# Value projection as three F32R products of split operands, with the reads of the residual rearranged around it

### What is the reference?

```python
def rat_read(res, W, gamma, beta, num_outputs):
    x = res.reshape(b, l, H, C)                      # H = 512, C = 4
    y = jnp.einsum('blhc,hoc->bloh', x, W)           # three outputs of 512 each
    mu = y.mean(-1, keepdims=True)
    var = y.var(-1, keepdims=True)
    yn = (y - mu) * jax.lax.rsqrt(var + EPS)
    return (yn * gamma + beta).reshape(b, l, num_outputs * H)

def attention(qkv_in, qkv_w, pos):
    q, k, v = jnp.split(qkv_in, 3, axis=-1)
    q = jnp.einsum('bli,oi->blo', q, qkv_w[0])       # then RoPE
    k = jnp.einsum('bli,oi->blo', k, qkv_w[1])       # then RoPE
    v = jnp.einsum('bli,oi->blo', v, qkv_w[2])       # 512 x 512 weight, float32
    ...                                              # causal softmax attention
```

### What was edited?

The values are made from operands split in two F32R parts: y's chunks 8 to 11 are written twice by ScalarE from PSUM (rounded to F32R, and in float32), GpSimd subtracts to get the low part, and the weight of v is split in the same way once, in block 0. Each of the 16 products of a block becomes three F32R matmuls (high x high, high x low, low x high). VectorE no longer takes out chunks 9 and 11 of the turn. The last read of a block stands at step 8 instead of 9; ScalarE's y stands one step behind its read; a tile's moments of x are taken at the step of the tile before; ScalarE's rounding of the last RoPE pair stands at step 9 instead of 7; the values have one staging tile instead of two; loads of x stand before the stores of the split q and k at the same step.

```diff
-        p_v = [sb(f"p_v{i}", [P, TB, H]) for i in range(2)]
+        p_v = sb("p_v", [P, TB, H])
...
-        READ_AT = {3 * t: (t, 0) for t in range(TB)} | {3 * t + 1: (t, 1) for t in range(TB)}
+        READ_AT, Y_AT = {0: 0, 3: 1, 6: 2, 8: 3}, {1: 0, 4: 1, 7: 2, 10: 3}
+        MOMENTS_AT = {0: 1, 3: 2, 6: 3, 10: 4}
+        def moments_at(blk, step):
+            tiles = [0] if (blk, step) == (0, 0) else []
+            tiles += [MOMENTS_AT[step]] if step in MOMENTS_AT else []
+            return [i for i in ((blk + 1) * TB + t for t in tiles) if i < NT]
+        def read_at(blk, step, table):
+            return [(blk + 1) * TB + table[step]] if blk + 1 < NBLK and step in table else []
...
# TensorE, values
                 for q in range(TB):
-                    pe.wait_ge(wkv_loaded, 16)
+                    pe.wait_ge(wvhi_ready, HCH)
+                    pe.wait_ge(wvlo_ready, HCH)
                     pe.wait_ge(emptied[4 + q], v_before(blk))
                     for ic in range(HCH):
-                        k = 2 * HCH + ic
-                        pe.wait_ge(emptied[4 + k % 4], turn1_before(blk, k) + 1)
-                        m = nc.tensor.matmul(ps[:, 4 + q, :], yT[:, k, P * q:P * q + P], wq[:, k, :],
-                                             start=(ic == 0), stop=(ic == HCH - 1))
+                        pe.wait_ge(yvhi_ready, HCH * blk + ic + 1)
+                        pe.wait_ge(yvlo_ready, HCH * blk + ic + 1)
+                        for j, (yh, wh) in enumerate(((yv_hi, wv_hi), (yv_hi, wv_lo), (yv_lo, wv_hi))):
+                            m = nc.tensor.matmul(ps[:, 4 + q, :], yh[:, ic, P * q:P * q + P], wh[:, ic, :],
+                                                 start=(ic == 0 and j == 0), stop=(ic == HCH - 1 and j == 2))
...
# VectorE, turn
-                for k in range(1, RD1 * HCH, 2):
+                for k in range(1, 2 * HCH, 2):
...
# VectorE and GpSimd, the steps
-                    if blk + 1 < NBLK and step in READ_AT:
-                        t, part = READ_AT[step]
-                        (read_b if part else read_a)((blk + 1) * TB + t)
+                    for i in moments_at(blk, step):
+                        read_a(i)
+                    for i in read_at(blk, step, READ_AT):
+                        read_b(i)
...
# ScalarE, turn
-                for k in range(0, RD1 * HCH, 2):
+                for k in range(0, 2 * HCH, 2):
...
+                for ic in range(HCH):
+                    k = 2 * HCH + ic
+                    act.wait_ge(turn1_mm, 12 * blk + k + 1)
+                    S.activation(yv_hi[:, ic, :], ps[:, 4 + ic, :], ACT.Identity, bias=bet1[:, k:k + 1],
+                                 scale=gam1[:, k:k + 1]).then_inc(yvhi_ready, 1)
+                    S.activation(yv[:, ic, :], ps[:, 4 + ic, :], ACT.Identity, bias=bet1[:, k:k + 1],
+                                 scale=gam1[:, k:k + 1]).then_inc(emptied[4 + ic], 1)
+                if blk == 0:
+                    for ic in range(HCH):
+                        act.wait_ge(wkv_loaded, 32)
+                        S.activation(wv_hi[:, ic, :], wv[:, ic, :], ACT.Copy).then_inc(wvhi_ready, 1)
...
# ScalarE, the steps
-                    if step < 8 and step % 2:
+                    if step in (1, 3, 5):
                         round_rope(blk, step // 2)
                     if step >= 8:
                         values(blk, step - 8)
-                    if blk + 1 < NBLK and step in READ_AT and READ_AT[step][1]:
-                        read_b((blk + 1) * TB + READ_AT[step][0])
+                    if step == 9:
+                        round_rope(blk, 3)
+                    for i in read_at(blk, step, Y_AT):
+                        read_b(i)
...
# GpSimd, ahead of a block's steps
+            def lower(blk):
+                for ic in range(HCH):
+                    pool.wait_ge(emptied[4 + ic], turn1_before(blk, 2 * HCH + ic) + 1)
+                    pool.wait_ge(yvhi_ready, HCH * blk + ic + 1)
+                    G.tensor_tensor(yv_lo[:, ic, :], yv[:, ic, :], yv_hi[:, ic, :].bitcast(F32),
+                                    ALU.subtract).then_inc(yvlo_ready, 1)
...
+                lower(blk)
+                if blk == 0:
+                    for ic in range(HCH):
+                        pool.wait_ge(wvhi_ready, ic + 1)
+                        G.tensor_tensor(wv_lo[:, ic, :], wv[:, ic, :], wv_hi[:, ic, :].bitcast(F32),
+                                        ALU.subtract).then_inc(wvlo_ready, 1)
...
# SyncE
+                    for i in read_at(blk, step, READ_AT):
+                        if i + 2 < NT:
+                            load(i + 2)
                     if step < 8 and step % 2:
                         store_qk(blk, step // 2)
-                    if blk + 1 < NBLK and step in READ_AT and READ_AT[step][1]:
-                        i = (blk + 1) * TB + READ_AT[step][0] + 2
-                        if i < NT:
-                            load(i)
```

More of the change, by code:

```diff
@@ L272, in program @@
         negm1 = sb("p_negmean", [P, NT])
-        XR, YR = 2, 6
+        XR, YR = 2, 5
         p_x = [sb(f"p_x{i}", [P, D]) for i in range(XR)]
@@ L278, in program @@
         reads_end = place[0]
-        wq = sb("p_wqkv", [P, 3 * HCH, H])
+        wq = sb("p_wqk", [P, 2 * HCH, H])
+        wv_hi = sb("p_wv_hi", [P, HCH, H], F32R)
+        wv_place = place[0]
+        wv = sb("p_wv", [P, HCH, H])
+        place[0] = wv_place
+        wv_lo = sb("p_wv_lo", [P, HCH, H], F32R)
         read1 = sb("p_read1", [P, DCH, RD1, HPC])
@@ L284, in program @@
         tab = [sb(f"p_cos_sin{i}", [P, 2, BLK]) for i in range(2)]
-        yT = sb("p_yT", [P, RD1 * HCH, BLK])
-        rt = sb("p_rope", [P, 2, 4, BLK])
+        yT = sb("p_yT", [P, 2 * HCH, BLK])
+        yv_hi = sb("p_yvT_hi", [P, HCH, BLK], F32R)
+        yv_place = place[0]
+        yv = sb("p_yvT", [P, HCH, BLK])
+        place[0] = yv_place
+        yv_lo = sb("p_yvT_lo", [P, HCH, BLK], F32R)
+        rt_place = place[0]
+        rt = sb("p_rope", [P, 2, 4, BLK])
+        rt_end, place[0] = place[0], rt_place
+        posi = sb("p_pos_i", [P, T // 8], I32)
+        ang = sb("p_angle", [P, T // 8])
+        kk = sb("p_turns", [P, T // 8])
+        sn = sb("p_sine", [P, 2, T // 8])
+        assert place[0] <= rt_end
+        place[0] = rt_end
         hi = sb("p_rope_hi", [P, 2, 2, BLK], F32R)
         lo = sb("p_rope_lo", [P, 2, 2, BLK], F32R)
-        p_v = [sb(f"p_v{i}", [P, TB, H]) for i in range(2)]
+        p_v = sb("p_v", [P, TB, H])
         p_st = sb("p_stats", [P, 2, 4, 6])
@@ L297, in program @@
         ones1 = sb("p_ones", [P, P])
-        posi = sb("p_pos_i", [P, T // 8], I32)
         invf = sb("p_inv_freq", [P, 1])
         cf = sb("p_causal_f32", [P, P])
-        ang = sb("p_angle", [P, T // 8])
-        kk = sb("p_turns", [P, T // 8])
-        sn = sb("p_sine", [P, 2, T // 8])
         place[0] = keep
@@ L309, in program @@
         ks = [sb(f"a_k{i}", [P, L], F32R) for i in range(NS)]
-        a_v = [sb(f"a_v{i}", [P, TPB, P]) for i in range(VR)]
+        a_v = [sb(f"a_v{i}", [P, TPB, P]) for i in range(VR - 1)]
         assert place[0] <= reads_end
+        a_v.append(sb(f"a_v{VR - 1}", [P, TPB, P]))
         a_p = [sb(f"a_p{i}", [P, L]) for i in range(PR)]
@@ L451, in program @@
             sem(n) for n in ("qk_mm", "v_mm", "rotated", "hi_ready", "lo_ready"))
-        split_stored, v_stored = sems("split_stored", 2), sems("v_stored", 2)
+        split_stored, v_stored = sems("split_stored", 2), sem("v_stored")
+        wvhi_ready, wvlo_ready = sem("wvhi_ready"), sem("wvlo_ready")
+        yvhi_ready, yvlo_ready = sem("yvhi_ready"), sem("yvlo_ready")
         slot_loaded, v_loaded = sems("slot_loaded", NS), sems("v_loaded", 3)
@@ L556, in qkv @@
                     if w:
-                        pe.wait_ge(wkv_loaded, 16)
+                        pe.wait_ge(wkv_loaded, 32)
                     for ic in range(HCH):
@@ L581, in project_pe @@
                 for step, _ in enumerate(qkv(blk)):
-                    if blk + 1 < NBLK and step in READ_AT and READ_AT[step][1] == 0 and (blk, step) != (0, 0):
-                        read((blk + 1) * TB + READ_AT[step][0])
+                    for i in read_at(blk, step, READ_AT):
+                        if i > TB:
+                            read(i)
                 if blk + 1 < NBLK:
@@ L749, in project_act @@
             S.preload_act_table_set(ACT_SET)
-            spare = p_v[0][:, :, :].rearrange("p a b -> p (a b)")
+            spare = p_v[:, :, :].rearrange("p a b -> p (a b)")
             def total(i):
@@ L795, in values @@
                 act.wait_ge(v_mm, 4 * blk + q + 1)
-                act.wait_ge(v_stored[blk % 2], 16 * (blk // 2))
-                S.activation(p_v[blk % 2][:, q, :], ps[:, 4 + q, :], ACT.Copy).then_inc(emptied[4 + q], 1)
+                act.wait_ge(v_stored, 16 * blk)
```

(17 more changed lines are left out.)

### What does the profiler show before the change?

One profiled execution on the slowest core, in us unless ns is written; L12 is line 12 of the kernel. 1 busy time (PEld: TensorE's weight loads), 2 busy tenths in 40 slices (PEclk: granted clock), 3 DMA queues, 4 the chain that ended last, 5 costly groups with the idle time before them and its releaser, 6 DMA issues.

```text
span 1669.2 us, 24979 instructions
## 1 busy us (share of the span) xinstructions
PE 1545.9 (93%) x9430; PEld 1159.3 (69%) x9430; DVE 1142.0 (68%) x1790; ACT 906.8 (54%) x1672; POOL 337.0 (20%) x327
## 2 busy tenths in 40 slices
PE   7999999999999985799999999799999999999976
PEld 6565555666666653678898777697778788875554
DVE  7877754888888866753473685874786864636776
ACT  5334235888888864555543656553557724552443
POOL 1434435555434500020002000012000002000001
PEclk8999999999999996799999999999999999999997
DMA  9658567999987735367677765567665656656632
GB/s 359 218 195 309 179 170 232 275 292 281 269 222 206 214 129 204 114 237 238 209 225 236 246 227 202 173 234 237 236 243 200 230 189 223 223 186 210 222 147 101
DMA packets 129624, 364.81 MB, mean 219 GB/s; under 512 B 15968, under 2 KB 45280, under 8 KB 114144
## 3 DMA queue, kind: packets, MB, share of 16 engines
q1 hardware_dynamic: 129216, 363.08, 67.1%
q10 hardware_dynamic: 288, 0.13, 0.0%
HBM read 277.04 MB, written 86.11 MB: 218 GB/s over the span
## 4 chain that ended last, share of the span: by engine, by line
PE 76%; DVE 13%; ACT 6%; issue 3%; DMA 2%; POOL 0%; SPq 0%; DVEq 0%; ACTq 0%
PE ps L1654 21%; PE ps L1666 8%; PE ps L561 7%; PE ps L1054 5%; PE ps L1041 4%; PE ps L1077 4%; PE ps L1566 4%; PE ps L1679 4%; PE ps L1597 3%; ACT a_p L1156 3%; PE ps L1551 3%; PE ps L1612 3%; PE ps L520 3%; PE ps L1624 2%; PE ps L533 1%
## 5 line engine op out<-in xcount | busy, mean ns | idle before, releaser
L1654 PE MATMUL ps<-m_y_split,m_win 128*128 128x512 f32 x1536 | 376.0, 398 | 2.9 <-issue 2.9
L1654 PEld LDWEIGHTS ps<-m_y_split,m_win 128*128 128x128 f32 x1536 | 285.1, 189 | 64.5 <-issue 7.5
L1098 DVE TENSOR_REDUCE a_negmax<-ps 128x1 f32<-128x640 f32 (+7 forms) x176 | 180.6, 1026 | 59.6 <-PE ps L1044 58.8
L1156 ACT ACTIVATE a_p<-ps,a_negmax 128x128 f32<-128x128 f32 (+7 forms) x256 | 188.6, 750 | 29.2 <-DVE a_negmax L1098 26.8
L1666 PE MATMUL ps<-m_wods,m_y_split 128*128 128x316 f32 x768 | 178.2, 321 | 3.0 <-DVE m_hT L1854 2.6
L1892 ACT ACTIVATE m_turned<-ps 128x512 f32<-128x512 f32 x128 | 75.1, 594 | 162.6 <-PE ps L1551 148.6
L1054 PE MATMUL ps<-ident,a_p 128*128 128x128 f32 x1152 | 157.6, 275 | 1.4 <-DVE a_pT L1111 1.2
L1041 PE MATMUL ps<-a_k,a_q 128*128 128x512 f32 (+3 forms) x384 | 123.9, 402 | 16.2 <-ACT a_p L1156 14.3
L1666 PEld LDWEIGHTS ps<-m_wods,m_y_split 128*128 128x128 f32 x768 | 127.7, 191 | 7.9 <-issue 3.9
L1054 PEld LDWEIGHTS ps<-ident,a_p 128*128 128x128 f32 x1152 | 123.7, 142 | 3.4 <-DVE a_pT L1111 1.9
L2039 POOL TENSOR_TENSOR m_scale<-m_scale,mhalf 128x2 f32<-128x2 f32 x16 | 12.0, 747 | 538.3 <-DVE m_scale L1790 538.3
(11 more groups left out here) (219 smaller groups left out, 2925.9 us busy)
## 6 DMA issues: line engine op xcount, KB each, us to landing
m_win<-mlp_in_split SPq DMA_DIRECT2D x128, 512.0 KB, 4.3
m_wods<-mlp_out_split SPq DMA_DIRECT2D x96, 316.0 KB, 3.3
m_wod<-in_wod1T SPq DMA_DIRECT2D x64, 316.0 KB, 2.9
p_xT<-in_xT SPq DMA_DIRECT2D x16, 1024.0 KB, 9.1
p_x<-in_x SPq DMA_DIRECT2D x16, 1024.0 KB, 10.5
a_q<-qk_split SPq DMA_DIRECT2D x64, 256.0 KB, 7.1
a_k<-qk_split SPq DMA_DIRECT2D x128, 128.0 KB, 7.2
mlp_in_split<-a_w_two SPq DMA_DIRECT2D x32, 512.0 KB, 5.8
```

The costliest lines, as they stand in the source:

```text
L1098: V.tensor_reduce(negmax[:, n % 4, 0:len(units[n][3])], by_head(n, score_banks(n)), AX_X, ALU.max, negate=True).then_inc(max_ready, 1)
L1156: m = S.activation(dst[:, j, :], src[:, j, :], ACT.Exp, bias=negmax[:, n % 4, j:j + 1], accum_out=rsum[:, si % 2, q * 4 + hh:q * 4 + hh + 1])
L1654: m = nc.tensor.matmul(bank_of("m", blk, step), win[s][:, wl, ic, :], y[k], start=(ic == 0 and p3 == 0), stop=(ic == HCH - 1 and p3 == 2))
```

### How long did it take before?

| | before |
|---|---|
| median of 3 runs, us | 1674.62 (1673.56 to 1676.0) |
| profiled execution: its own time, its span, us | 1670.99, 1669.2 |
| granted TensorE clock, mean of the span | 0.968 |
| busy over the span, us | PE 1545.9, VectorE 1142.0, ScalarE 906.8, GpSimd 337.0 |
| busy in the stretch 40 to 240 us, us | PE 195.8, VectorE 149.3, ScalarE 68.2, GpSimd 77.9 |
| granted clock in that stretch | 1.00 |
| PE idle before q, k and value products (L561, L571), us | 0.0 |
| PE idle before the transposes L533, us, 20 to 270 us | 4.2 (ScalarE's copy of the values 2.1, ScalarE's yT 1.4, ScalarE's y 0.7) |
| PE idle before the reads L520, us, 20 to 270 us | 3.6, all for the transfer of xT |
| the weights' second transfer (k and v, 2 MB) | issued at 28.25 us, 13.4 us to landing |

### What happened to the run time?

Run time stayed within half a per cent, down by 0.33%.

| | before | changed |
|---|---|---|
| median, us | 1674.62 (7 runs, 1673.42 to 1678.66) | 1668.87 (7 runs, 1667.4 to 1672.93) |
| ratio to before, 95% interval | | 0.9967 (0.9953 to 0.998) |
| profiled execution: its own time, its span, us | 1670.99, 1669.2 | 1672.93, 1671.1 |
| first product of block 0, us | 46.38 | 47.02 |
| attention's first scores, us | 270.62 | 267.34 |

The kernel became 5.75 us faster, just under half of the 11.6 us that were forecast; 1668.87 us lies inside the range of 1657 to 1670 us, near its upper end. The profiled execution of the kernel before was faster than all seven timed ones and that of the changed kernel was the slowest of seven, so the two spans must not be subtracted. Blocks 1 to 3 of the first stage can be compared: in the two traces of the changed kernel (the second one is in the table of experiments) their lengths agree within 0.1 us.

A forecast was written before the change was run, and what follows sets the result against it. The prediction took TensorE to bound the first stage; cheaper value products save 2.9 us a block, 11.5 us over four blocks, and the rest shifts with it: 1674.6 - 11.6 = 1663 us, range 1657 to 1670.

The forecast's parts named there:

- TensorE bounds the stage: First stage: TensorE is busy 195.8 of 200 us at the full clock and loses about 1 us a block at the turn.
- three F32R matmuls in place of a float32 one save 2.9 us a block: Value products: 48 F32R matmuls at 0.227 us, 10.9 us, replace 13.8 us a block; 11.5 us saved over four blocks.
- a block still gains about 3 us: End of a block: the wait may not shrink with the products, yet the block gains about 3 us.
- the chain behind the last read: From the last read's end to the turn's fourth chunk: 10.5 us instead of 9.5, with GpSimd's root behind the last low parts.
- ScalarE's eight writes: Behind k = 7 ScalarE writes eight chunks instead of two, beside TensorE's work; the values are wanted only 40 us later.
- block 0 gains like the others: Block 0: the saving of 2.9 us a block was counted over all four blocks, despite 5 us more GpSimd work for the weight.
- GpSimd holds VectorE's first RoPE pair to about 60 us: Block 0: GpSimd holds the first roots, and so VectorE's first RoPE, to about 60 us, just before TensorE wants that bank.
- The sum: Whole kernel: 1674.6 - 11.6 = 1663 us.
- the rest of the kernel shifts with it: After the first stage: the rest is fed by TensorE and shifts with it, 1674.6 - 11.6 = 1663 us.
- The strongest way to end slower: Late rounding and GpSimd's queue cost 4 us in three blocks, block 0's split weight 5 us: 1680 us; chance of slower 0.04.

### Why the prediction had the direction right and the size wrong

The kernel became 5.75 us faster because three F32R matmuls take less time than the float32 one in whose place they stand, in an order of work that lets most turns use it: neither part alone gave that much (the whole change has a ratio of 0.9967 to before, the order alone 0.9983, the products alone 1.0016). The gain is just under half of the 11.6 us that were forecast, for two reasons. A block that nothing disturbs gained 2.2 instead of 2.9 us, because the products saved a little less than reckoned and most of what they saved came back at the turn. And block 0 gained nothing, because VectorE waits there for a transfer that the new order wants earlier. In the traces block 0 is the larger part, 5.5 of 8.3 us. In medians the two parts aren't separated as well: the transfer, put right, gave back 1.2 and 2.2 us of the 5.9 us that were missing.

**Forecast: TensorE bounds the stage, and three F32R matmuls in place of a float32 one save 2.9 us a block.** The first half held. The second was too large: F32R matmuls of 512 columns started 0.233 us apart where 0.227 us was reckoned, 48 of them 11.2 us, against 13.8 us in float32, so 2.6 us a block. Measured with nothing but the products changed, the stretch from a block's first q product to its turn went from 55.5 to 53.0 us, 2.4 to 2.5 us shorter.

**Forecast: a block still gains about 3 us, since the chain behind the last read is only 1 us longer and the read stands earlier.** This step came out 0.7 to 0.8 us a block too large. Blocks 1 and 2 gained 2.2 us each (62.3 to 60.1 us) and block 3 gained 2.1 us. Of the 2.2 us the new order alone gave 1.5 (62.3 to 60.8 us with float32 values) and the products 0.7. The chain was about as forecast: in block 2 the read ended at 213.1 us and the turn's later transposes began at 224.0 us, 10.9 us where 10.5 was reckoned and 9.5 was measured before. GpSimd did hold the root behind the last low parts, as these lines of VectorE and GpSimd in the changed kernel show:

```profile
220.78 0.23 DVE L687 TENSOR_SCALAR p_yscale<-p_yscale,rstd 128x3 f32<-128x3 f32 x1 [2.08 <-POOL p_yscale L891]
```

```profile
217.35 2.58 POOL L902 TENSOR_TENSOR p_rope_lo<-p_rope,p_rope_hi 128x512 fp32r<-128x512 f32 x2 [1.56 <-ACT p_rope_hi L839]
219.89 0.86 POOL L891 TENSOR_TENSOR p_yscale<-p_yscale,mhalf 128x3 f32<-128x3 f32 x1
```

VectorE waited 2.1 us there instead of 1.0. What the forecast put at nothing is the end of the turn: it had ScalarE's eight writes of y's value chunks beside TensorE's work, but they stand between the transposes and the next q product. That product now waits 0.23 us for them, and the stretch from the turn's later transposes to it grew from 4.2 us to 4.6 us; in the new order with float32 values, which has four such writes, it took 4.2 us. The whole turn took 5.3 us with those float32 values and 7.05 us with the F32R ones, so 1.7 of the 2.4 to 2.5 us came back.

**Forecast: block 0 gains like the others; GpSimd holds VectorE's first RoPE pair to about 60 us, which TensorE doesn't feel.** This is the step that failed most, and in the traces the largest part of the shortfall. The forecast makes 58.8 - 2.9 = 55.9 us for the block, and it took 61.4 us in the profiled execution, 2.6 us more than before. The first pair came at 61.6 us, near the forecast, and for a reason beside the one given: VectorE stood 4.3 us at the transfer of x for tile 5, whose moments are now taken first. GpSimd alone would have held it about as long, since with the moments in the read's own step VectorE stood 5.2 us at its first root. TensorE did feel the late pair, by a way round that the forecast didn't follow, which had no term for the transfers of x. The stores of the pair came later, SyncE issued them in order, and the load of tile 7 stands behind them, at 71.3 us. In the kernel before it was issued at 70.2 us, hardly sooner, but the moments of tile 7 started only at 89.2 us there, and nothing waited. Now x of tile 7 landed at 81.8 us, VectorE wanted it from 78.4 us on, ahead of the centring of tile 6, and the last read waited 2.0 us, y 1.4 us, and the transposes behind ran at a granted clock of 0.50 and took 1.3 us longer. With nothing changed but that load issued ahead of the stores, at 64.2 us, block 0 took 56.8 us instead of 61.4 us (in a second pair of traces 56.5 instead of 60.1 us) and attention's first scores started at 262.0 us instead of 267.3 us; the lines of the scores' products, with their first and last start, in the changed kernel and in that one:

```profile
L1104 PE MATMUL ps<-a_k,a_q x384: 220/410/775, 267.3 to 605.1; 128*128 128x512 f32 x144, 128*128 128x128 f32 x16, 128*128 128x256 f32 x16, 128*128 128x384 f32 x16
```

```profile
L1106 PE MATMUL ps<-a_k,a_q x384: 220/408/689, 262.0 to 599.3; 128*128 128x512 f32 x144, 128*128 128x128 f32 x16, 128*128 128x256 f32 x16, 128*128 128x384 f32 x16
```

GpSimd's split isn't what held block 0: with float32 values, where GpSimd splits nothing, VectorE still stood 3.5 us at x of tile 7 and TensorE 1.3 us before that read.

VectorE's instructions started in the order of its queue, so one that waited for a transfer held later ones that were ready: the read of tile 6 was complete and its centring stood behind the moments of tile 7 for 3.4 us. The Trainium skill, "Perfetto Trace Analysis", section "Tensor Engine Instruction (MATMUL, LD_WEIGHTS)", calls ACT, DVE and GPSIMD "strict FIFO", and the trace agrees with these 3.4 us.

**The sum.** First scores were forecast 11.6 us earlier, at 259.0 us. They came at 267.3 us, 8.3 us later than that: 0.6 us ahead of block 0, 5.5 us in block 0, 1.3 us in blocks 1 and 2, 0.8 us in block 3. Of the 5.5 us in block 0 the late transfer is 4.6 us by the traces. What the transfer doesn't explain is then 0.9 us in block 0, 1.3 us in blocks 1 and 2 and 0.8 us in block 3, 3.0 us together, beside the 0.6 us of the start. The medians lack 5.9 us; less these 3.0 us, about 2.9 us are left for the late transfer and the start in an ordinary execution, an estimate from these rows.

**Forecast: the rest of the kernel shifts with it.** Attention took 337.6 us before, from its first to its last score product, 337.8 us with the change and 337.3 us with the earlier load as well. What follows took between 1060.2 and 1066.0 us in ten traces. In the one trace of the kernel before it took 1061.0 us, in the two of the changed kernel 1066.0 and 1065.7 us. A tail made 5 us longer by the change would leave it slower than before, with first scores only 3.3 and 2.1 us earlier in these traces; the medians say 5.75 us faster, so this isn't a cost of the change in ordinary executions.

**The strongest way to end slower** was put as 4 us lost at three turns and 5 us of waiting for the split weight. Nothing like it came in the whole change. The nearest was the order of before with the F32R products: there the turns of blocks 0 to 2 waited 2.8 us each for y, in part with a lowered clock behind it, and the kernel took 1677.8 us, 1.0016 of before (1.0006 to 1.0026).

**The two parts of the change need each other.** The new order with float32 values gave a ratio of 0.9983 (0.9975 to 0.9992), the F32R products in the old order 1.0016 (1.0006 to 1.0026), the whole 0.9967 (0.9953 to 0.998). The products shorten the two value steps that hide the chain from the read to y, and the order puts a third step behind the read and takes the moments of x out of VectorE's way; undoing the moments alone cost blocks 1 and 2 1.1 us each.

**What stays open.** The earlier load is worth 4.6 and 3.6 us of block 0 in two pairs of traces, but 1.2 us in medians taken in separate sets and 2.2 us in medians taken side by side, with overlapping intervals (0.9967 and 0.9968 against 0.9959 and 0.9953). Both profiled executions of the changed kernel were the slowest of their set and those of the other kernel among the fastest, so part of the traced difference may belong to those executions, the lowered clock above all (1.3 us). That the transfer costs block 0 is shown; how much in an ordinary execution isn't. The first product came between 46.2 and 49.7 us in kernels whose start is nearly the same. This goes with the clock: the granted clock from 43 to 46 us was 1.00 in the five traces where it came at 47.0 us or sooner, and 0.50 to 0.54 in the five where it came later, and the 32 transposes ahead of it took 3.71 us in the first and 5.0 to 6.5 us in the others. One of the two traces of the changed kernel is of each kind, so the edits don't decide it; what does is open.

### What carries over to other kernels?

- When the bounding engine's work shrinks, reckon the chain that it was hiding as well: here 2.4 to 2.5 us less work in a block gave 0.7 us, since 1.7 us came back at the turn. Move the start of the chain (the read, the moments) together with the saving.
- Work taken one tile ahead needs its data one tile earlier: here the load was issued at about the same time as before, and the need came 10.8 us sooner. Look at where on the transfer's issuing queue that load stands, and what the instructions in front of it wait for; here a load behind stores went out 7.1 us later than ahead of them.
- Compare stages, not spans: in one trace each the spans said 1.9 us slower where seven timed runs said 5.75 us faster.

### What did the runs show of the hardware?

- With short idle times at the turn (1.4 us for y, then 0.7 us for the values) the 36 transposes of block 0 took 5.72 and 5.73 us in the two traces of the changed kernel, at a granted clock of 0.50 over their first 2.5 us. With the moments in the read's step they took 5.83 us in block 0 and 4.38 us in blocks 1 and 2, behind the same waits of 1.1 and 0.7 us. So such an idle time can bring the lower clock and need not. Behind waits of 2.8 us for y, with the F32R products in the old order, the transposes of blocks 0 and 1 had stretches at 0.50 and those of block 2 ran at 1.00. The Trainium skill, "TensorE: Matmul & The Clock Gate", section "What's actually happening", has two levels, 1.2 and 2.4 GHz; the rows agree, with 0.50 and 1.00.
- Two waits of 2.0 and 2.8 us before the last read of block 0, both with GpSimd's split moved behind RoPE, were each followed by a read of 7.02 and 6.91 us instead of 3.71 us; a wait of 2.0 us in the whole change was followed by one of 3.78 us.
- F32R matmuls of 512 columns started 0.233 us apart in the value steps and 0.227 us apart in the MLP of the kernel before.
